# Attention tails reordered: contexts turned earlier, a Gram-Schmidt norm later, one group's layer norm and gelu's table moved

**Profiler page.** The page is one execution under the profiler, slowest core; times in us unless marked ns, Lnnn a source line. Parts: engine busy times, 40 slices in busy tenths (PEclk is TensorE's granted clock), DMA queues, the critical chain, the costliest instruction groups (busy, mean ns, idle before and its releaser), DMA issues.

```text
span 340.1 us, 8990 instructions
## 1 busy us (share of the span) xinstructions
PE 305.1 (90%) x3047; PEld 214.3 (63%) x3047; DVE 235.9 (69%) x1488; ACT 233.2 (69%) x451; POOL 185.3 (55%) x235
## 2 busy tenths in 40 slices
PE   2999698799999999879999867999999989799993
PEld 2776356465766766754777454666666767467782
DVE  4688655686878878486165676888988956842274
ACT  3935517788889888756453477989989995554722
POOL 7860006988788898322000089999989870541000
PEclk9999789999999999999999999999999999999997
DMA  8367998999999900000000210000000000000012
GB/s 216 73 168 168 220 223 189 216 217 218 224 226 223 210 9 3 0 2 2 0 0 3 85 39 4 2 4 0 3 2 3 2 1 3 2 0 2 0 45 82
DMA packets 51017, 26.25 MB, mean 77 GB/s; under 512 B 5478, under 2 KB 50204, under 8 KB 50972
## 3 DMA queue, kind: packets, MB, share of 16 engines
q1 hardware_dynamic: 50156, 25.09, 36.1%
q10 hardware_dynamic: 816, 0.59, 0.6%
HBM read 20.95 MB, written 1.05 MB: 65 GB/s over the span
## 4 chain that ended last, share of the span: by engine, by line
PE 60%; SPq 15%; POOL 7%; DVE 7%; ACT 5%; issue 4%; DMA 1%; DVEq 0%
PE P L645 14%; PE P L774 8%; PE P L620 8%; PE P L764 8%; PE P L670 8%; POOL WORK L417 5%; PE P L633 3%; SPq L325 3%; DVE WORK L1322 3%; SPq L319 2%; PE P L731 2%; PE P L655 2%; SPq L281 2%; PE P L616 1%; ACT WORK L1018 1%
## 5 line engine op out<-in xcount | busy, mean ns | idle before, releaser
L417 POOL TENSOR_TENSOR WORK<-WORK,MX 128x1024 f32<-128x1024 f32 x64 | 120.1, 1897 | 79.2 <-DVE MX L1322 79.1
L1018 ACT ACTIVATE WORK<-P 128x1024 f32<-128x1024 f32 x64 | 64.9, 1015 | 17.0 <-PE P L645 17.0
L645 PE MATMUL P<-CST,WORK 128*128 128x128 f32 x512 | 68.2, 276 | 6.6 <-ACT WORK L1018 2.7
L645 PEld LDWEIGHTS P<-CST,WORK 128*128 128x128 f32 x512 | 55.4, 141 | 29.7 <-issue 25.3
L1322 DVE CUSTOM_DVE_ANT_0 WORK<-P,FS 128x128 f32<-128x128 f32 x256 | 56.5, 286 | 18.6 <-PE P L620 15.0
L1011 ACT ACTIVATE WORK<-WORK 128x1024 f32<-128x1024 f32 x64 | 67.2, 1050 | 0.8 <-POOL WORK L417 0.8
L1322 DVE CUSTOM_DVE_ANT_0 WORK<-P,CST 128x128 f32<-128x128 f32 x256 | 56.5, 286 | 14.5 <-PE P L620 14.5
L670 PE MATMUL P<-WORK,VP 128*32 128x128 f32 x1024 | 41.4, 279 | 2.3 <-DVE gcm L1305 1.6
L1322 DVE DVE_READ_ACCUMULATOR2_ANT MX<- 128x1 f32 x512 | 42.5, 83 | 0.0
L620 PE MATMUL P<-KM,QF 32*128 32x512 f32 x256 | 36.5, 640 | 1.4 <-DVE MX L1322 1.3
L670 PEld LDWEIGHTS P<-WORK,VP 128*32 128x32 f32 x1024 | 24.1, 109 | 13.3 <-issue 12.8
(11 more groups left out here) (180 smaller groups left out, 528.1 us busy)
## 6 DMA issues: line engine op xcount, KB each, us to landing
FS<-in_fside_Bx16xSxS SPq DMA_DIRECT2D x64, 256.0 KB, 6.4
WORK<-in_x SPq DMA_DIRECT2D x4, 256.0 KB, 5.4
W<-in_L_cond_W SPq DMA_DIRECT2D x4, 256.0 KB, 3.1
KM<-WORK SPq DMA_DIRECT2D x16, 64.0 KB, 4.6
KM<-FS SPq DMA_DIRECT2D x16, 64.0 KB, 1.9
out<-WORK SPq DMA_DIRECT2D x4, 256.0 KB, 2.3
V<-MSK SPq DMA_DIRECT2D x2, 256.0 KB, 5.5
V<-MSK SPq DMA_DIRECT2D x1, 384.0 KB, 5.0
```

The lines of the kernel that those rows point to most:

```text
L417: pool.tensor_tensor(SE[:, c, :, :], SE[:, c, :, :], MX[:, c, :, None].to_broadcast([128, HU, S]), ALU.subtract).then_inc(a_sub, 1)
L645: ins = tr(P[:, 4 + hh // 4, S * (hh % 4):S * (hh % 4) + S], SE[:, v % 4, hh, :], ident)
L1018: af(pT[:, v % 2, :, :].rearrange("p h k -> p (h k)"), P[:, 4:6, :].rearrange("p a k -> p (a k)"), ACT.Copy).then_inc(a_pT, 1)
```

**Starting point.**

| what | value |
|---|---|
| median of 3 runs | 342.22 us (340.8 to 342.76) |
| the profiled execution: its own time | 341.94 us |
| the profiled execution: span from first to last instruction | 340.1 us |
| mean granted TensorE clock | 0.984 of full speed |
| TensorE busy | 305.1 us (90%) |
| VectorE busy | 235.9 us (69%) |
| ScalarE busy | 233.2 us (69%) |
| GpSimd busy | 185.3 us (55%) |
| chain of work that ended last, by engine | TensorE 60%, DMA queue of SyncE 15%, GpSimd 7%, VectorE 7%, ScalarE 5% |

**Reference program.**

```python
# layer 1 (the second layer is alike, with a causal mask and the exact gelu)
scores = jnp.einsum('bhqd,bhkd->bhqk', q / math.sqrt(HEAD_DIM), k) + attention_bias
scores = jnp.where(src_mask, -jnp.inf, scores)
probs = jax.nn.softmax(scores, axis=-1)
ctx = jnp.einsum('bhqk,bhkd->bhqd', probs, v).transpose(0, 2, 1, 3).reshape(B, S, D)
x = x + (ctx @ Wo + bo)
h = _ln(x) * g2 + beta2
ff = _gelu2(h @ W1 + b1) @ W2 + b2
return x + ff
```

```python
# gram_schmidt(U), gram_schmidt(V): column by column
q = Q[:, i]; q = q / (jnp.linalg.norm(q) + EPS)
coeffs = q @ Q[:, i + 1:]
Q = Q.at[:, i + 1:].add(-jnp.outer(q, coeffs))
```

**Modification.** It has four parts, and each acts in both layers.

1. TensorE turns the contexts of groups 0 and 1 right behind the last scores and their maxima, ahead of the transposes of unit 29; the output projection of group 0, and the last `pv`, are placed one step earlier in its list.
2. ScalarE takes the norm of the last Gram-Schmidt step after the evacuation of unit 30 instead of ahead of that of unit 28; its copies of the contexts of groups 0 and 1 move to either side of `exps` of unit 30.
3. The normalisation of group 0 is done by ScalarE with four activations (scale and bias per row) instead of by VectorE with four operations.
4. The table for gelu is loaded by hand behind the last `Exp`, ahead of that normalisation; before, it was loaded at the first gelu. The turned contexts (`cT`) get a place of their own.

```diff
--- before.py
+++ after.py
@@ -211,7 +211,7 @@
         pT = work(4096, 2, HU, S)
         cs = work(6144, 2, 2 * S)
 
-        cT = work(1024, 2, GW)
+        cT = within(bias_flat, 1024, 2, GW)
         cS = within(bias_flat, 4096, 2, GB, D)
         hT = within(bias_flat, 5120, 2, GW)
         gT = (within(bias_flat, 6144, NF, GW), work(2048, NF, GW))
@@ -234,6 +234,7 @@
         stats_done, newton, st_var, st_log, st_rstd = sem("stats_done"), sem("newton"), sem("variance"), sem("log_variance"), sem("rstd_ready")
         p_norm, p_T, p_xT, p_back, p_nat, p_q, p_qf, p_kf, p_vm, p_v = (sem(n) for n in (
             "normed", "transposed", "xT_ready", "x_back", "x_natural", "qk_ready", "q_evacuated", "k_evacuated", "v_product", "v_ready"))
+        p_mean, p_first = sem("means_for_act"), sem("normed_by_act")
         km_zero, bo_sum = sem("k_copies_zeroed"), sem("bo_plus_bv_wo")
         km_landed = [sem(f"k_copies{g}") for g in range(NG)]
         a_qk, a_add, a_sub, a_exp, a_T, a_pT, a_pv, a_cs, a_ct, a_rs, a_ctx = (sem(n) for n in (
@@ -446,7 +447,8 @@
             def residual(l, g):
 
                 grp = slice(GB * g, GB * g + GB)
-                pool.wait_ge(m_n, NG * l + g // 2 * 2 + 2)
+                pool.wait_ge(p_first, l + 1)
+                pool.wait_ge(m_n, (NG - 1) * l + g // 2 * 2 + 1)
                 x1 = V if l else X
                 bias = B2B[:, l:l + 1, :].to_broadcast([128, GB, D])
                 if l == 0:
@@ -696,22 +698,22 @@
                         transposes(2 * b - 2)
                         pv(2 * b - 3)
 
-                transposes(NU - 3)
-                pv(NU - 4)
                 pe.wait_ge(a_add, 2 * NU * (l + 1))
                 turn_context(l, 0)
                 turn_context(l, 1)
+                transposes(NU - 3)
+                pv(NU - 4)
                 back(B - 3)
+                out_projection(l, 0)
                 transposes(NU - 2)
-                out_projection(l, 0)
                 pv(NU - 3)
                 out_projection(l, 1)
                 transposes(NU - 1)
                 turn_context(l, 2)
                 pv(NU - 2)
                 back(B - 2)
+                pv(NU - 1)
                 out_projection(l, 2)
-                pv(NU - 1)
                 back(B - 1)
 
             def turn_context(l, g):
@@ -734,7 +736,7 @@
             def feed_forward(l):
                 def turn(g):
                     n = NG * l + g + 1
-                    pe.wait_ge(m_n, n)
+                    pe.wait_ge(*((p_first, l + 1) if g == 0 else (m_n, n - 1 - l)))
                     if g < 2:
                         bank = 4 + g
                         pe.wait_ge(a_pT, NU * (l + 1))
@@ -919,6 +921,13 @@
                 af(NL[:, h], NT[:, h], ACT.Ln).then_inc(st_log, 1)
                 act.wait_ge(st_log, n)
                 af(NY[:, h], NL[:, h], ACT.Exp, scale=-0.5).then_inc(st_rstd, 1)
+
+            def normed_here(dst, src, g):
+
+                for j in range(GB):
+                    b = GB * g + j
+                    ins = af(dst[:, g % 2, j, :], src[:, b, :], ACT.Identity, bias=NMR[:, b:b + 1], scale=NY[:, b:b + 1])
+                ins.then_inc(p_first, 1)
 
             act.wait_ge(su_dve, 1)
             af(EMB[:, 6, :], EMB[:, 5, :], ACT.Sin).then_inc(su_act, 1)
@@ -1029,18 +1038,23 @@
                     exps(2 * b - 2)
                     evac(2 * b - 3)
                     exps(2 * b - 1)
-                    gs_norm_of(GS * l + b)
+                    if b < B - 1:
+                        gs_norm_of(GS * l + b)
                     evac(2 * b - 2)
 
+                out_projection(l, 0)
                 exps(NU - 2)
+                out_projection(l, 1)
                 evac(NU - 3)
-                out_projection(l, 0)
-                out_projection(l, 1)
                 exps(NU - 1)
                 evac(NU - 2)
+                gs_norm_of(GS * l + B - 1)
                 evac(NU - 1)
                 out_projection(l, 2)
                 rstd_of(3 + 2 * l, 0)
+                act.preload_act_table_set("gelu_and_others" if l else "gelu_apprx_sigmoid_and_others")
+                act.wait_ge(p_mean, 1 + l)
+                normed_here(cS, V if l else X, 0)
 
             def out_projection(l, g):
                 act.wait_ge(o_T, NG * l + g + 1)
@@ -1184,7 +1198,7 @@
                 step(v.scalar_tensor_tensor(NMR[:, h], mean2, -0.5, y, ALU.mult, ALU.mult))
                 after(0)
 
-            def mean_of(n, half):
+            def mean_of(n, half, to_act=False):
 
                 h = slice(half * B // 2, (half + 1) * B // 2)
                 dve.wait_ge(st_rstd, n)
@@ -1195,7 +1209,11 @@
                 after(0)
                 step(v.scalar_tensor_tensor(y, t, 1.5, y, ALU.add, ALU.mult))
                 after(0)
-                step(v.scalar_tensor_tensor(NMR[:, h], MV[:, h, 0], -0.5, y, ALU.mult, ALU.mult))
+                ins = v.scalar_tensor_tensor(NMR[:, h], MV[:, h, 0], -0.5, y, ALU.mult, ALU.mult)
+                if to_act:
+                    ins.then_inc(p_mean, 1)
+                    return
+                step(ins)
                 after(0)
 
             def normed(dst, src, g, done):
@@ -1360,11 +1378,11 @@
                 rstd(2 * l + 2, 0, by_act=True)
                 row_sums(B - 2)
                 context(B - 2)
-                mean_of(3 + 2 * l, 0)
+                mean_of(3 + 2 * l, 0, to_act=True)
                 copy_ctx(B - 1)
-                normed(cS, x1, 0, m_n)
                 row_sums(B - 1)
                 context(B - 1)
+                dve.wait_ge(p_mean, 1 + l)
                 normed(cS, x1, 1, m_n)
                 out_projection(l, 2)
                 out_projection(l, 3)
@@ -1406,7 +1424,7 @@
                         for j in range(GB):
                             stats(X, GB * g + j)
                         if g == 1:
-                            dve.wait_ge(m_n, NG)
+                            dve.wait_ge(m_n, NG - 1)
                             rstd(3, 0)
                             dve.wait_ge(m_T, NG)
                             normed(xn, X, 0, p_norm)
```

**Outcome.** Faster: a run takes 0.77% less time than it did.

The median went from 342.6 us to 339.5 us (8 runs each; 340.8 to 343.24 before, 337.91 to 341.16 after). The medians are 3.1 us apart. The ratio of after to before, estimated over all runs and not from the two medians, is 0.9923, 95% interval 0.9895 to 0.9951: some 2.6 us, between 1.7 and 3.6 us, faster.

A forecast was written before the change was run, and what follows sets the result against it. The prediction took hand-overs between TensorE, ScalarE and VectorE as the bound where the change acts. Terms 0.4 + 0.8 gave 1.2 to 1.3 us per tail, 2.4 us in all: 342.2 - 2.4 = 339.8 us, range 338.4 to 341.4.

The forecast's parts named there:

- Filling TensorE's hole: Behind the last scores TensorE idles 1.21 us ahead of unit 29's transposes; turning the contexts (1.09 us) there fills it.
- Size of the reorder: Only 0.3 to 0.5 us gained by the end of the transposes, as ScalarE's copies slip between exponentials and evacuations.
- The last Gram-Schmidt norm: Without this norm in front, ScalarE's evacuation that unit 29's transposes wait for comes about 0.6 us sooner.
- The last product with V: No longer behind an output projection, it comes about 1.5 us earlier, taking VectorE's last context off the path.
- Normalisation by ScalarE: After the table load (1.28 us), four activations take 1.5 us; group 0 is ready at about 148.8, 0.4 us earlier.
- The table load: The first gelu's stall behind the load until 152.53, some 0.7 to 0.8 us, disappears.
- The sum: Second up-projection 1.2 to 1.3 us earlier in the first layer; about the same in the second, perhaps less 0.1 or 0.2.
- Everything behind shifts along: Work behind each layer's second up-projection moves earlier with it, giving 2.4 us in all.
- The way to the other side: ScalarE becomes the limit: copy (0.6 us) and norm (1.1 us) delay 1.7 us against 0.8 won, twice: 344.0 us.

**Why the prediction was right, and where it was off.**

The prediction was 339.8 us, 2.4 us less than before; measured were 339.5 us and a ratio of 0.9923, about 2.6 us. The direction, the size and the place of the gain were right. The split between its parts was not, and that the size came out so close was in part luck: the reorder's gain was put far too low, and the normalisation on ScalarE, a loss, stood among the gains.

**The main cause is the new order of work on TensorE and ScalarE.** With the order alone, VectorE normalising and the table loaded late as before, the kernel took 339.14 us (ratio 0.993, interval 0.9903 to 0.9958), as fast as the whole change. With the other two parts alone it took 341.37 us (ratio 0.9989, interval 0.9965 to 1.0012). In the first layer, from the start of the last scores to the turn of group 0 for the feed-forward part, the order alone took off 1.73 us (18.37 to 16.64 us).

- *Filling TensorE's hole.* The step said that TensorE idles 1.21 us behind the last scores while the contexts could be turned, and this held: the trace has them at that place, and turning them late again moved the turn of group 0 back by 0.79 us.
- *Size of the reorder.* The step gave 0.3 to 0.5 us by the end of the transposes, because ScalarE's copies would slip in between. It was mis-sized: the transposes of unit 31 came 1.07 us sooner. Unit 30's transposes did start only 0.20 us sooner. ScalarE's copies of the contexts did slip in, and those transposes waited for its evacuation of unit 29. But the first output projection (1.06 us) was done in that wait; before, it stood between the transposes of units 30 and 31. So the trace reads; the move was not tried alone. The prediction did not give that move its own term.
- *The last Gram-Schmidt norm.* The step said that without it in front ScalarE's evacuation behind the last scores would come 0.6 us sooner, and it came 0.59 us sooner (4.47 against 5.06 us after the last scores). At the turn of group 0 the norm's place alone was worth 0.32 us: with it back in front, TensorE had the contexts to turn and waited only 0.18 us. With the 0.79 us of the contexts that leaves some 0.6 of the 1.73 us for the output projection's move, the last product's and what the parts share; these were not tried alone.
- *The last product with V.* The step said that it would come 1.5 us earlier, no longer behind an output projection, and take VectorE's last context off the path. It came 2.45 us earlier (13.63 against 16.08 us after the last scores). In the kernel before, VectorE's copy of that context had waited 0.52 us for it, with group 0's normalisation behind. With the new order and VectorE normalising this wait is gone, which by the trace is 0.48 of the 1.73 us.
- *Normalisation by ScalarE.* The step said that it would have group 0 ready 0.4 us sooner than before. The turn came 1.05 us sooner, but that was the order's doing. Its start was put at 146.0 + 1.28 = 147.3 us. It began at 147.22 us, but in an execution that had come 0.70 us late to this tail, so measured from the last scores it began 0.8 us sooner than forecast. The four activations took 1.65 us, against 1.5 us forecast from rows with another source. VectorE was free in that execution at 147.04 us and needs 1.11 us. With the normalisation given back to VectorE the turn came another 0.68 us sooner and the kernel took 336.68 us (ratio 0.9855, interval 0.9823 to 0.9888), clearly faster than the change. This part is a loss that the forecast booked as a gain. What it left out was the comparison with VectorE in the new order.
- *The table load.* The step said that the stall of the first gelu, 0.7 to 0.8 us, would go. It went, and was worth 0.59 us: from the turn of group 0 to the second up-projection the kernel took 4.68 us with the late load and 4.09 us with the early one. While ScalarE normalises, though, the early load stands ahead of the normalisation and delays it by 0.48 us, so the early load brings only 0.09 us there. The two parts add up only if the normalisation stays on VectorE.
- *The sum.* Forecast were 1.2 to 1.3 us in the first tail; it was 1.63 us (23.05 to 21.42 us), made of -1.73 (order), +0.68 (load and normalisation in series on ScalarE), -0.59 (stall), with 0.01 of rounding. The second tail gained 1.03 us up to the turn of group 0. With the 4.14 us that kernels with the early load took behind it at full clock it would be at 21.66 us, 1.57 us below before. Both together make 3.2 us, within the measured 1.7 to 3.6 us. The profiled execution, 1.1 us shorter than that of before, shows less because it came 0.70 us late to the first tail and its clock fell in the second.
- *Everything behind shifts along.* This held: from the second up-projection of the first layer to the last scores of the second it is 117.95 us before and 117.90 us after, and from the second up-projection of the second layer to the end 44.97 and 44.95 us. In the six other kernels the first of these is 117.83 to 117.97 us in five and 118.85 us in one, where the granted clock was 0.89 between 200 and 215 us; the second is 44.87 to 45.96 us.
- *The way to the other side*, ScalarE as the limit, was right as a mechanism and too large in size: ScalarE did become the chain from 144.88 to 148.88 us, by the load and the normalisation and not by the copy and the Gram-Schmidt norm (the norm ended at 143.44 us, and the evacuation behind it waited for TensorE until 143.96 us), and it cost 0.7 us a layer, less than the order gave.

The table load took 1.28 us, and from the end of the last exponential (145.90 us) to the next activation (147.22 us) 1.32 us passed. The Trainium skill, page "ScalarE: Activation LUTs", section "What ACT_TABLE_LOAD costs", gives 1283 ns for the load, which the trace confirms, and a drain of about 1380 ns on top for every switch; no such time shows here, and the measurement decides. The same section gives 186 ns and 0.833 ns per element for an activation, 93 ns more for each per-partition operand, and 93 ns of overlap between neighbours. An estimate worked out from it for 128 elements with a per-partition scale and bias is 479 ns for one and 1.64 us for four; the trace has 484 ns and 1.65 us.

**What to carry to other kernels.**

Before moving work to an engine that is idle on average, compare when each engine could start it and how long it takes there in the new order: VectorE could have begun group 0's normalisation at 147.04 us for 1.11 us, ScalarE could not before 147.22 us and needed 1.65 us, behind a table load that would otherwise have been hidden. Work whose inputs have long been there belongs into the waits of a tail, as the contexts did here (0.79 us with their copies); an operation that only lengthened such a wait (the Gram-Schmidt norm, 1.1 us long) is worth less once the wait is filled (0.32 us). A change of several parts can win as a whole with a part that loses; time the parts from a common mark in the trace, since whole spans carry delays from elsewhere.

**What the runs showed of the hardware that was not expected.**

In three profiled kernels (the change, the change with the Gram-Schmidt norm back in its place, and the change with the contexts turned late) TensorE stands idle for 1.38 to 1.39 us ahead of the turn of group 0, and in three of these six tails the granted clock then fell to the lower level, 1.2 GHz, during the following turn or up-projection. Windows of the kernel with the Gram-Schmidt norm back, second layer:

```profile
285.00:286.90 1.90, 0.45 (x3) 0.21 (x3) 1.34 (x7) 1.82 (x5) 0.00 (x0) 1.00 0.00 0
286.90:288.60 1.70, 1.70 (x8) 1.37 (x8) 1.67 (x6) 0.75 (x1) 1.27 (x1) 0.57 0.00 0
288.60:290.60 2.00, 1.99 (x4) 0.78 (x4) 0.06 (x1) 0.63 (x2) 1.95 (x2) 0.51 0.04 8
290.60:292.20 1.60, 1.60 (x16) 1.50 (x15) 0.11 (x1) 1.36 (x2) 1.52 (x2) 1.00 0.00 0
```

A fall cost 1.2 to 1.5 us where it came: in the change's second tail 23.13 us were taken against 21.66 us worked out for full clock; here 23.14 us against 17.82 + 4.14 = 21.96 us. In the ten tails of the other five kernels that idle time was 0.58 to 0.91 us and the clock did not fall there. Whether these falls are a second price of the serial work on ScalarE stays open: three are too few, and each kernel has one trace. The clock also differs outside the tails. The kernel with the order alone had no fall in its tails, and yet its median was 2.46 us above that of the same kernel with the early table load (339.14 against 336.68 us), where the tails account for 0.59 + 0.56 = 1.15 us. In the profiled executions a further 1.00 us lies between the second up-projection of the second layer and the end (45.87 against 44.87 us), at a granted clock of 0.63 against 0.93 in the last 9 us. Why it differs there was not tried.
